# Where ScalarE's copy of the attention output stands in its queue: before or after the unit's exponentials

### What does this kernel compute?

```python
xn = layernorm(x)                                   # x: 4 x 2048 x 2048
q = (xn @ Wq).reshape(B, T, 16, 128); k = xn @ Wk; v = xn @ Wv
scores = einsum('bihd,bjd->bhij', q, k) / sqrt(128) # causal mask
out = einsum('bhij,bjd->bihd', softmax(scores), v)
attn = out.reshape(B, T, 2048) @ Wo + bo
ffn = (silu(xn @ w_gate.T) * (xn @ w_up.T)) @ w_down.T
y = x + attn + ffn
```

### What was edited?

`stageB_AV` is split in two: `stageB_AVmm` holds the matmuls, `stageB_AVev` the ScalarE copy. In the loop the copy of unit u-4 is now queued after `stageA1` of unit u, that is, after its exponentials, and `stageA2` of unit u-1. The tail after the loop is written with the two parts, with the transposes of the next unit queued between them.

```diff
-        def stageB_AV(info):
-            nonlocal ve_avevac_last, ac_avevac_last
+        def stageB_AVmm(info):
...
                     last = emit_i("tensor", f, "PE")
-            wait("scalar", "PE", last + LAG)
-            ac_avevac_last = emit_i("scalar", lambda E, h=h, g=g, avp=avp: E.copy(
-                qT[:, h * 1024 + g * 256: h * 1024 + (g + 1) * 256], avp[:, 0:256]), "AC")
+            info["avmm"] = last
+
+        def stageB_AVev(info):
+            nonlocal ve_avevac_last, ac_avevac_last
+            u, h, g = info["u"], info["h"], info["g"]
+            wait("scalar", "PE", info["avmm"] + LAG)
+            ac_avevac_last = emit_i("scalar", lambda E, h=h, g=g: E.copy(
+                qT[:, h * 1024 + g * 256: h * 1024 + (g + 1) * 256], psE[:, 0:256]), "AC")
             av_war["w"] = ("AC", ac_avevac_last)
...
             if u >= 4:
-                stageB_AV(infos[u - 4])
+                stageB_AVmm(infos[u - 4])
             if u >= 3:
                 stageB_T(infos[u - 3])
             infos.append(stageA1(u, h, g))
             if u >= 1:
                 stageA2(infos[u - 1])
+            if u >= 4:
+                stageB_AVev(infos[u - 4])
         stageA2(infos[-1])
-        stageB_AV(infos[N_U - 4])
-        for uu in range(N_U - 3, N_U):
-            stageB_T(infos[uu])
-            stageB_AV(infos[uu])
+        for uu in range(N_U - 4, N_U):
+            stageB_AVmm(infos[uu])
+            if uu + 1 < N_U:
+                stageB_T(infos[uu + 1])
+            stageB_AVev(infos[uu])
```

### What did one profiled run look like?

How to read it: one execution, slowest core, us unless ns; L and a number is a source line. 1 busy time by engine, 2 the same in 40 slices (tenths; PEclk the granted TensorE clock), 3 DMA queues, 4 the chain that set the end, 5 groups by cost and what they waited for, 6 DMA issues and landing times.

```text
span 2275.6 us, 26359 instructions; the slowest of 8 cores (2266.1 to 2275.6 us)
## 1 busy us (share of the span) xinstructions
PE 1930.6 (85%) x10113; PEld 932.1 (41%) x10113; DVE 839.0 (37%) x1468; ACT 354.8 (16%) x562; POOL 38.5 (2%) x77
## 2 busy tenths in 40 slices
PE   0434777777777699999999999999999999999998
PEld 0322344444444344444444444444444444444443
DVE  3555455555556321224224224224134133134134
ACT  3341334334334100000000000000000000000000
POOL 0000000000000000000000000000000000000000
PEclk9766989989988899999999999999999999999999
DMA  9320110110100446236246246245245245255153
GB/s 272 121 98 23 28 20 10 20 19 10 19 1 1 74 74 111 43 70 111 37 75 111 34 78 107 35 81 103 36 85 97 36 90 92 37 94 89 37 98 148
DMA packets 15192, 155.07 MB, mean 68 GB/s; under 512 B 1824, under 2 KB 1824, under 8 KB 4192
## 3 DMA queue, kind: packets, MB, share of 16 engines
q0 software_dynamic: 10176, 118.76, 29.8%
q1 hardware_dynamic: 3600, 25.20, 3.0%
q10 hardware_dynamic: 1296, 9.44, 1.3%
HBM read 263.49 MB, written 8.39 MB: 119 GB/s over the span
## 4 chain that ended last, share of the span: by engine, by line
PE 80%; DVE 8%; issue 5%; ACT 3%; DMA 2%; DVEq 0%; ACTq 0%; SPq 0%; POOLq 0%
PE scores L620 20%; PE scores L631 19%; PE scores L667 10%; PE psF L307 5%; PE scores L553 5%; PE psE L667 5%; PE psF L667 5%; PE scores L371 3%; PE psE L490 3%; PE psT L457 2%; ACT pool L405 2%; DMA xtS<-x 2%; DVE pool L473 2%; DVE stats L389 2%; PE scores L381 1%
## 5 line engine op out<-in xcount | busy, mean ns | idle before, releaser
L620 PE MATMUL scores<-xnT,pool 128*128 128x512 bf16 x2048 | 462.9, 379 | 27.2 <-DVE y_sb L682 26.3
L631 PE MATMUL scores<-xnT,pool 128*128 128x512 bf16 x2048 | 462.9, 379 | 0.0
L647 DVE TENSOR_TENSOR qT<-qT,scores 128x512 bf16<-128x512 bf16 x128 | 88.1, 688 | 817.2 <-PE scores L631 817.2
L620 PEld LDWEIGHTS scores<-xnT,pool 128*128 128x128 bf16 x2048 | 199.3, 98 | 272.5 <-issue 34.7
L631 PEld LDWEIGHTS scores<-xnT,pool 128*128 128x128 bf16 x2048 | 200.4, 98 | 241.7
L641 ACT ACTIVATE qT<-scores 128x512 bf16<-128x512 f32 x128 | 76.4, 597 | 1262.0 <-PE scores L620 1262.0
L667 PE MATMUL scores<-pool,qT 128*128 128x512 bf16 x1024 | 241.9, 379 | 0.0
L405 ACT ACTIVATE pool<-scores,stats 128x512 bf16<-128x512 f32 (+2 forms) x144 | 173.4, 1206 | 273.4 <-DVE stats L389 209.8
L667 PE MATMUL psE<-pool,qT 128*128 128x512 bf16 x512 | 194.0, 379 | 17.6 <-DVE qT L647 17.3
L667 PE MATMUL psF<-pool,qT 128*128 128x512 bf16 x512 | 194.0, 379 | 0.0
L682 DVE TENSOR_TENSOR y_sb<-y_sb,scores 128x512 f32<-128x512 f32 x256 | 164.5, 684 | 55.8 <-PE scores L667 55.7
(11 more groups left out here) (57 smaller groups left out, 1005.2 us busy)
## 6 DMA issues: line engine op xcount, KB each, us to landing
pool<-wg_l POOLq DMA_DIRECT2D x16, 2048.0 KB, 16.4
pool<-wu_l POOLq DMA_DIRECT2D x16, 2048.0 KB, 27.8
pool<-wd_l POOLq DMA_DIRECT2D x16, 2048.0 KB, 14.8
xtS<-x SPq DMA_DIRECT2D x16, 1024.0 KB, 5.9
y_sb<-x_own ACTq DMA_DIRECT2D x8, 1024.0 KB, 42.9
pool<-wq_l POOLq DMA_DIRECT2D x16, 512.0 KB, 6.0
pool<-wo_l POOLq DMA_DIRECT2D x4, 2048.0 KB, 16.9
y<-y_sb SPq DMA_DIRECT2D x8, 1024.0 KB, 3.9
```

The costliest lines, as they stand in the source:

```text
L620: return E.matmul(gb[:, :], wg_sb[:, dc * 512 + hq * 128: dc * 512 + (hq + 1) * 128], xnT[:, dc * 1024 + th * 512: dc * 1024 + (th + 1) * ...
L631: return E.matmul(ub[:, :], wu_sb[:, dc * 512 + hq * 128: dc * 512 + (hq + 1) * 128], xnT[:, dc * 1024 + th * 512: dc * 1024 + (th + 1) * ...
L647: ve_hact[(s, pair)] = emit_i("vector", lambda E, d=dsth, pair=pair, ub=ub: E.tensor_mul(d, gs[pair % 2], ub[:, :]), "VE")
```

### How fast was the old version?

| what | value |
|---|---|
| time before, median of 2 runs | 2377.64 us (2279.27 and 2476.02) |
| profiled execution, its own time | 2277.28 us |
| its span, slowest core (all cores) | 2275.6 us (2266.1 to 2275.6) |
| mean granted TensorE clock | 0.95 |
| TensorE busy, whole span | 1930.6 us, 85% |
| VectorE busy, ScalarE busy | 839.0 us, 354.8 us |
| attention, 207 to 775 us: TensorE, VectorE, ScalarE busy | 415.80, 297.63, 203.53 us of 568 |
| granted clock in that stretch | 0.90 |
| TensorE idle ahead of scores for exponentials (250 to 750 us) | 68.5 us |
| TensorE idle ahead of transposes for the VectorE copies (same) | 38.1 us |

### What did the forecast say?

TensorE's own order of work was taken to bound the attention stage. Stalls of 90 us in 16 heads plus 5 us for the last two, less 15 us back, gave +80 us: 2357 us, range 2305 to 2385 us.

### Did it help?

Run time went up by 6.3%.

The changed kernel took 2424.94 us, the kernel before 2279.18 us beside it; the ratio is 1.0631, with a 95% interval of 1.0606 to 1.0656. It is slower by about 146 us. Single executions of either kernel came out far above these, up to 2749.47 and 2627.28 us; ratios and comparisons leave those out.

What follows compares the result with a forecast made beforehand.

Steps and rivals of the forecast that it cites:

- The mechanism of the wait: Attention stage, TensorE: each P.V product waits for the last exponential and the 0.37 us copy from shared psE; 5.6 us a head.
- the clock: TensorE's granted clock in the attention stage, 0.90: no term in the sum, only said to rise with the added pauses.
- a way to a smaller loss: Attention stage: stalls cost only what later queues would have waited anyway, and the granted clock rises; then about 2290 us.
- What VectorE gives back: Transposes behind g=0: their 1.96 us wait for VectorE shrinks as its backlog clears, so 2.5 us lost counts as 1.2.
- The middle wait: P.V product behind g=1: starts at 614.31 us before, after the copy's end at 616.3 then; 2.0 us lost.
- The further 15 us back: Attention stage: some 15 us return because VectorE and the score banks have caught up after each stall.
- the first wait: P.V product behind g=0: 641.94 us before, 643.94 + 0.37 then, given as 644.4; 2.5 us lost.
- The new tail: Code after the loop, with transposes between product and copy: its new order changes nothing on TensorE.

### Why the prediction had the direction right and the time too low

The kernel got 146 us slower because TensorE now waits, ahead of about three P.V products in each head, for ScalarE to finish the newest exponentials and then the late copy out of the one bank that all products share, and because it then runs the matmuls behind these waits at a lower granted clock. The waits are about 130 us. With the products alternated between two banks and the copy still late, the kernel took 2276.98 us, as fast as before (2280.26 us beside it). With the copy early and only a wait for the last exponential added ahead of each product, it took 2416.62 us. With the copy late and the pauses filled with extra matmuls, it took 2368.84 us, 56 us less than with the pauses empty.

- **The mechanism of the wait was forecast and held:** a late copy delays the next product, behind g = 0, 1 and 2 but not behind g = 3, where a Q projection hides it. The trace after shows waits of 2.85, 3.23 and 2.41 us there and nothing behind g = 3, except in the last three heads, which have no Q projection behind them.
- **The step that failed is the clock.** The forecast sum had no term for it and gave no reason for leaving it out. It came in only as a way to a smaller loss: the granted clock "rises with the added pauses". It fell instead. Over the 400 us from 300 to 700 us it went from 0.91 to 0.88 on core 1, and to 0.82 on the core that was slowest after the change. On core 1 the products and transposes ran 46.4 us longer, while scores, masks and Q projection ran 21.8 us faster, a net 24.6 us. The slowest core took 18.2 us more than core 1, with the same waits, a lower granted clock and slower matmuls. Together that is some 43 us of the 68 us between the forecast +80 us and the 147.7 us by which the span grew. With 8 extra matmuls put into the pauses, a run of 16 product matmuls behind a pause took 1.91 us instead of 3.57, and the kernel got 56 us back. That is more than 43 us because the clock then stood above that of the kernel before (0.97 against 0.91 from 300 to 700 us).
- **The waits were sized too low:** forecast were 2.5, 2.0 and 2.4 us in each of 16 heads and 5 us for the last heads, some 115 us. Measured on core 1 were 132.7 us in 48 places. The sum left out the 0.25 us between the end of the copy and the start of the product, an estimated 12 us in 48 waits, and it counted the first head, which has none of them. The middle wait was read where TensorE's scores ran slowly: before the change they took 2.5 us from first start to product (611.80 to 614.31 us). After it they took 1.24 us at full clock, and the rest of that time became wait. From first score to product the turn went from 2.51 us to 4.47 us (671.69 to 676.16), which is +1.96 us, so the forecast of lost time held there.
- **What VectorE gives back held:** forecast were 1.3 us a head, 21 us in 16 heads, as the transposes no longer meet its backlog. On the same core their waits fell from 39.1 to 15.9 us, 23 us.
- **The further 15 us back, from VectorE and score banks that have caught up, were too many:** the other waits gave back 8 us, and of that the scores' waits for exponentials only 2.1 us (75.5 to 73.4). With the waits themselves, idle time grew by 101.6 us where the sum had 80, which is 22 us of the shortfall. The remaining 3 us of it lie outside these groups of matmuls.
- **Two slips of arithmetic changed little:** 643.94 + 0.37 is 644.31 and not 644.4, so the first wait should read 2.4 us, and 80 us on the 2279.3 us named as base is 2359 us; the forecast 2357 us is 80 us on the profiled execution's 2277.3 us.
- **The new tail changed nothing,** as forecast: the order of work on each engine is the same, and with two banks the kernel has this tail too and is as fast as before.

The rows of this clock are those behind the pauses: the granted clock was 1.00 during an empty 3 us, and 0.64 and 0.50 in the 4 to 5 us of matmuls behind two of them. By the Trainium skill (TensorE: Matmul & The Clock Gate, What's actually happening) the throttled state is the default and activity releases it, so pauses should lower the clock and not raise it. The traces agree: filling the pauses raised the slowest core's mean over the whole kernel from 0.927 to 0.959.

### What carries over to other kernels?

An instruction that frees a buffer belongs ahead of long work in its engine's queue, or the buffer needs a second bank; with one bank, a 0.37 us copy behind the exponentials cost about 130 us of waits, and with two its place made no difference. When waits of 2 to 3 us are added to a TensorE stream, look for a second price in the matmuls behind them: compare the mean duration of the same group before and after. And when a wait is estimated from one sample of a timeline, read the clock of that sample first, since slow matmuls and a wait can stand for the same time.

### What was unexpected about the hardware?

TensorE with extra, useless matmuls finished sooner. 8 matmuls of 512 columns in 45 of the pauses brought the changed kernel from 2424.94 to 2368.84 us, and the mean of a 256-column product matmul on the slowest core from 357 to 276 ns.

Cores with the same program and equal waits differ in what the clock does to them. In the profiled execution of the changed kernel, cores 0 and 1 waited 129.1 and 129.9 us ahead of the products, yet they spanned 2423.3 and 2405.1 us at mean granted clocks of 0.927 and 0.936. Before the change the cores lay between 2266.1 and 2275.6 us. Why one core loses more clock than its neighbour to the same pauses stays open; no run here tells it.
